# A fused transformer layer on one core: transposes of the identity put into TensorE's waits at both ends

### What does this kernel compute?

```python
def reference(x, ln1_g, ln1_b, Wq, Wk, Wv, Wo, ln2_g, ln2_b, Wf1, Wf2, ffn_w):
    x = x + 0.5 * layernorm(x) @ sign(ffn_w).T          # first sign layer
    y = layernorm(x)
    h = layernorm(y) * ln1_g + ln1_b
    Q, K, V = phi(h @ Wq), phi(h @ Wk), h @ Wv          # phi = elu + 1, 16 heads
    S, z = cumsum(K^T V over rows), cumsum(K over rows) # causal linear attention
    y = y + concat((Q S) / max(Q z, 1e-6)) @ Wo
    y = y + gelu((layernorm(y) * ln2_g + ln2_b) @ Wf1) @ Wf2
    x = x + y
    return x + 0.5 * layernorm(x) @ sign(ffn_w).T       # second sign layer
```

### Which lines change?

A helper `keep_busy(n)` issues n transposes of the 128x128 identity into the first 128 columns of the PSUM bank `av[1]`, at points of the prologue and the tail where nobody reads them. It waits for no semaphore and raises none. There are 36 of them in the prologue (12 + 2x1 + 14 + 2x4) and 50 in the tail (24 + 8 + 2 + 16).

```diff
+            def keep_busy(n):
+
+                for _ in range(n):
+                    pe.transpose(av[1][:, 0:P], ident[:], ident[:])
+
+            keep_busy(12)
             for g in range(2):
                 pe.wait_ge(rows_set["ffn1"], (g + 1) * NH)
                 turned_half((pr_k, pr_q)[g], rows["ffn1"], g).then_inc(head_rows_turned, 1)
+                keep_busy(1)
             pe.wait_ge(signT_set, 1)
             for g in range(2):
                 pe.wait_ge(head_u_set, g + 1)
                 sign_ffn_half(sc[g], g).then_inc(head_ffn_filled, 1)
+            keep_busy(14)
             for g in range(2):
                 pe.wait_ge(rows_set["ln1"], (g + 1) * NH)
                 turned_half((mx, ks)[g], rows["ln1"], g).then_inc(head_xn_turned, 1)
+                keep_busy(4)
...
                 last.then_inc(tail_wo_filled, 1)
+            keep_busy(24)
             for g in range(2):
                 pe.wait_ge(rows_set["ln2"], (B - 1) * NC + (g + 1) * NH)
                 turned_half(sc[g], rows["ln2"], g).then_inc(tail_ln2_turned, 1)
+                keep_busy((8, 2)[g])
...
                 last.then_inc(tail_wf2_filled, 1)
+            keep_busy(16)
             for g in range(2):
                 pe.wait_ge(rows_set["ffn2"], (B - 1) * NC + (g + 1) * NH)
                 turned_half(sc[g], rows["ffn2"], g).then_inc(tail_rows_turned, 1)
```

### Where does the old version spend its time?

How to read it: one execution, slowest core, us unless ns; L and a number is a source line. 1 busy time by engine, 2 the same in 40 slices (tenths; PEclk the granted TensorE clock), 3 DMA queues, 4 the chain that set the end, 5 groups by cost and what they waited for, 6 DMA issues and landing times.

```text
span 570.5 us, 19380 instructions
## 1 busy us (share of the span) xinstructions
PE 534.3 (94%) x8557; PEld 455.9 (80%) x8557; DVE 371.2 (65%) x1053; ACT 313.8 (55%) x619; POOL 79.6 (14%) x129
## 2 busy tenths in 40 slices
PE   3999999999999999999999999999999999999964
PEld 2688889787887889877897878878898788987864
DVE  5589656956486745958459565786549684484632
ACT  3666554765457563664647555476536747275330
POOL 4303000300021000300003000130003100010021
PEclk9999999999999999999999999999999999999977
DMA  6000000001000010000000010000100000000000
GB/s 202 24 5 2 22 1 3 3 2 39 3 2 2 1 40 2 2 2 26 16 2 2 2 40 2 2 2 3 38 2 2 3 3 20 2 2 3 21 0 20
DMA packets 12003, 8.12 MB, mean 14 GB/s; under 512 B 1552, under 2 KB 11408, under 8 KB 11920
## 3 DMA queue, kind: packets, MB, share of 16 engines
q1 hardware_dynamic: 7696, 4.92, 3.0%
q10 hardware_dynamic: 4224, 1.97, 1.3%
HBM read 4.79 MB, written 2.10 MB: 12 GB/s over the span
## 4 chain that ended last, share of the span: by engine, by line
PE 80%; ACT 8%; DVE 8%; issue 1%; POOL 1%; DMA 0%; ACTq 0%; SPq 0%; POOLq 0%; DVEq 0%
PE avs L557 11%; PE pr_k L431 9%; PE mx L400 9%; PE sc L523 8%; PE pr_q L431 6%; PE ks L484 5%; PE mx L422 4%; PE sc L431 4%; PE avs L431 3%; PE ks L505 3%; PE avs L540 3%; PE pr_k L491 3%; PE mx L380 3%; PE mx L387 3%; DVE probs L934 2%; PE mx L411 2%
## 5 line engine op out<-in xcount | busy, mean ns | idle before, releaser
L918 DVE SCALAR_TENSOR_TENSOR kT<-e_k,r_k 128x512 f32<-128x512 f32 x64 | 46.6, 729 | 67.3 <-ACT r_k L757 67.1
L934 DVE TENSOR_TENSOR probs<-sc,causal 128x512 f32<-128x512 f32 x128 | 82.3, 685 | 4.6 <-PE sc L523 3.0
L794 ACT ACTIVATE oT<-ks 128x512 f32<-128x512 f32 x63 | 37.8, 600 | 80.8 <-PE ks L484 80.8
L557 PEld LDWEIGHTS avs<-v_aug,probs 128*64 128x64 f32 x2048 | 65.6, 137 | 12.1 <-issue 9.3
L557 PE MATMUL avs<-v_aug,probs 128*64 128x65 f32 x2048 | 74.6, 225 | 0.1
L523 PEld LDWEIGHTS sc<-qT,kT 64*64 64x64 f32 x2048 | 48.7, 133 | 13.4 <-issue 9.9
L523 PE MATMUL sc<-qT,kT 64*64 64x128 f32 (+1 forms) x2048 | 59.3, 253 | 0.0
L756 ACT ACTIVATE e_k<-pr_k 128x512 f32<-128x512 f32 x64 | 38.3, 599 | 32.6 <-PE pr_k L431 32.0
L400 PE MATMUL mx<-wo_sb,oT 128*128 128x128 f32 x448 | 52.3, 275 | 0.0
L400 PEld LDWEIGHTS mx<-wo_sb,oT 128*128 128x128 f32 x448 | 51.7, 192 | 0.6
L918 DVE SCALAR_TENSOR_TENSOR qT<-e_q,r_q 128x512 f32<-128x512 f32 x64 | 43.8, 685 | 6.2 <-ACT r_q L762 6.2
(11 more groups left out here) (184 smaller groups left out, 1052.6 us busy)
## 6 DMA issues: line engine op xcount, KB each, us to landing
out<-x SPq DMA_DIRECT2D x16, 64.0 KB, 2.1
x_in<-in_L_attn_x ACTq DMA_DIRECT2D x15, 64.0 KB, 2.5
x_in<-in_L_attn_x ACTq DMA_DIRECT2D x7, 128.0 KB, 2.4
out<-x SPq DMA_DIRECT2D x7, 128.0 KB, 1.8
w_raw<-in_L_attn_Wv SPq DMA_DIRECT2D x1, 512.0 KB, 3.8
w_raw<-in_L_attn_Wk SPq DMA_DIRECT2D x1, 512.0 KB, 4.5
w_raw<-in_L_attn_Wq SPq DMA_DIRECT2D x1, 512.0 KB, 5.3
wo_sb<-in_L_attn_Wo SPq DMA_DIRECT2D x1, 512.0 KB, 7.2
```

The costliest lines, as they stand in the source:

```text
L557: last = pe.matmul(av_rows[r, e, c, 0:HEAD + 1], probs[:, e, c, r], v_aug[:, c, p, e, 0:HEAD + 1], start=False, stop=(c == NC - 1), skip_g ...
L918: dve.scalar_tensor_tensor(to[:, p % 2, :], e[:], 1.0, r[:], ALU.min, ALU.add).then_inc(phi_set, 1)
L934: dve.tensor_tensor(probs[:, e, :, :].rearrange("p (m n) t -> p m n t", n=2), sc[e][:].rearrange("p (m n t) -> p m n t", n=2, t=P), causal ...
```

### What were the times without the change?

| | |
|---|---|
| time, median of 3 runs | 570.48 us (570.25 to 571.4) |
| the profiled execution, its own time | 572.29 us |
| its span in the profile | 570.5 us |
| TensorE matmul busy | 534.3 us, 94% of the span |
| VectorE busy | 371.2 us, 65% |
| ScalarE busy | 313.8 us, 55% |
| GpSimd busy | 79.6 us, 14% |
| TensorE's share of the chain of waits that ended last | 80% |

### Did it help?

About level: a run takes 0.41% less time than it did.

The changed kernel takes 569.49 us, the median of 8 runs (568.81 to 569.99). The kernel before, run beside it and earlier, has a median of 571.44 us over 8 runs (570.25 to 573.09). The two medians stand 1.95 us apart; the ratio of the runs is given as 0.9959, with a 95% interval of 0.9946 to 0.9971, which is some 2.3 us less, 1.7 to 3.1 by the interval. The gain is clear of noise, and small. The profiled execution of the changed kernel took 568.99 us and has a span of 567.2 us, 3.3 us less than the one before.

What follows compares the result with a forecast made beforehand. TensorE was taken to bound the kernel, waiting at half clock where the change acts. Gains of 2.3, 0.9 and about 0.5 us, less 0.2 for fillers, gave -3.5, 567.0, stated as 567.2; range 566.1 to 571.9.

Steps and rivals of the forecast that it cites:

- The clock falls in the wait and comes back only after the up-projection: Tail, wait behind the out-projection: clock falls from 2.4 to 1.2 GHz and returns only after the up-projection.
- The tail gains 2.3 us, less up to 0.2 for fillers ahead of real work: Tail: 32 down passes end near 558.1 instead of 560.37, 2.3 us; fillers straight ahead of real work cost 0.2.
- The last transposes and sign matmuls gain 0.9: End of the kernel: with the clock held, the last transposes and sign matmuls should give 0.9 us more.
- The prologue gains 0.5: Prologue: an earlier clock gives about 0.5 us, by estimate from the durations.
- The sum of -3.5, and 567.0 from it: Whole kernel: tail, last stage and prologue gains, less filler cost, give -3.5 us, 567.0.
- The way to the other side: transposes do not raise or hold the clock, 571.8 us: Prologue and tail: clock not raised or held, fillers delay second transpose pair and up-projection, 571.8 us; slower 0.28.

### Why the prediction came out as it did

The main cause of the measured gain is TensorE's clock in the tail. Without the fillers the granted clock falls to 0.50, which is 1.2 GHz, while TensorE waits for the layer norm behind the last out-projection, and the up-projection runs at half speed. With the fillers it stays at 1.00, which is 2.4 GHz. That it is the clock, and not just the filled wait, is shown by fillers of 8 columns in place of 128: they kept TensorE busy as long, the clock fell to 0.50 all the same, and the tail took 14.76 us. From the start of the last out-projection group to the end of the down-projection the tail took 14.62 us in the profiled execution before, and takes 12.70 in that of the changed kernel. With the tail's fillers alone the kernel took 569.66 us, as good as the whole change (569.49), and with only the 24 transposes behind the out-projection 569.57, the tail again at 12.70.

The prediction was 567.2 us, within 566.1 to 571.9, with 0.52 for faster. The direction and the range held. The gain was forecast at 3.3 us; timed it was 2.3 (1.7 to 3.1). Point by point:

- **The clock falls in the wait and comes back only after the up-projection.** So it was in the trace that was read. It is not so in every run: with the fillers of the prologue alone, the profiled execution had the clock back within the up-projection, and its tail took 13.69 us.
- **The tail gains 2.3 us, less up to 0.2 for fillers ahead of real work.** Measured 1.92. That the GeLU table load would let through only 0.25 us was exact: the first GeLU moved from 8.40 to 8.15 us behind the last out-projection group. From its end to the end of the 32 down passes it took 3.95 us instead of the forecast 3.6. The two fillers straight ahead of the up-projection were off the path: with them or without, the first GeLU came 8.15 or 8.14 us behind the out-projection group, as the table load sets it.
- **The last transposes and sign matmuls gain 0.9.** Measured 0.79 (5.53 to 4.74).
- **The prologue gains 0.5.** Measured 0.92 in the trace (16.09 to 15.17). An idle wait of VectorE for the sign matmuls, 0.50 us, had closed as well, and the estimate names no such wait. The input came 0.16 us later in that execution (first statistics at 4.74 and not 4.58), so the loop started 0.76 earlier by the trace's own time.
- **The sum of -3.5, and 567.0 from it.** The trace bears out the sum: 0.92 + 1.92 + 0.79 less the late input, and the last sign matmul ends 3.41 us earlier. That it comes so close is partly luck, as 0.4 us too little in the prologue stands against 0.3 too much in the tail and the end. The step that failed is the subtraction from 570.48. The 3.5 us were read off one execution that itself took 572.29 us; the timed runs of then took 570.25 to 571.4. Part of the loss seen in the trace was most likely not in those runs; their own clocks are not known, but two of the three times, 570.25 and 570.48, are those of the later runs that kept a clock of 0.996. Taken from its own execution, the sum gives 568.8, and the profiled execution of the changed kernel took 568.99. In later runs of the kernel before, 16 of 21 had a mean clock of 0.982 to 0.988 and took 571.75 to 572.34 us, while 4 had 0.996 and took 570.22 to 570.48. Against these last the changed kernel gains only about 0.9 us (569.49 against a middle of 570.42), against the others about 2.7 (middle about 572.2). With the fillers all eight runs stand at 0.997 to 0.999.
- **The way to the other side: transposes do not raise or hold the clock, 571.8 us.** They do both: in the prologue the clock rose after transposes alone, a pair of them falling from 0.69 to 0.44 us before the first matmul behind them had run. The price of that way was sound, though, in the prologue: it put the second pair of transposes there some 0.9 us later. With fillers of 8 columns in the same waits, which did not raise the clock in the prologue or hold it in the tail, that pair started 0.88 us later, counted from the first statistics. The kernel was slower than before, 573.37 us, ratio 1.0014 (1.0003 to 1.0026), some 0.8 us where 1.3 were priced.

On that last point the Trainium skill ("TensorE: Matmul & The Clock Gate", Part 4: PE-mode transpose) says that the fast clock does not engage for transposes. These float32 transposes of 128 columns differ: the pair went from 0.69 to 0.44 us behind nothing but transposes, and 24 of them kept the granted clock at 1.00 through the wait. The measurement decides.

Two things stay open. The prologue's share in the timed runs: with its fillers alone the ratio was 0.9988 (0.9977 to 1.0), and at like clocks its runs lie some 0.7 us under the kernel before (571.4 at 0.987 against 572.2 at 0.982 to 0.988, in the middle), but the whole change is not measurably better than the tail's fillers alone (569.49 and 569.66 us). And whether the 26 other fillers of the tail make the good case surer than the 24 do: one run of four with the 24 alone took 571.13 us at a clock of 0.990, and none of thirteen with all 50 went below 0.993.

### What carries over to other kernels?

Where TensorE waits a few microseconds between dense stages, compare the duration of one and the same instruction on both sides of the wait; if it grows as here (a pair of transposes from 0.44 to 0.69 us), harmless work in that wait can pay. Here transposes of 128 columns served, and matmuls of 8 columns in the same places did not. Size the fillers so that they end before the awaited data even at half clock, put them behind the last real work, and test whether the first group alone is enough. Before subtracting a loss that one trace shows, compare that execution's own time and clock with the other runs: a loss that varies from run to run is worth its mean, not what one trace shows.

### What did the runs show of the hardware that was not expected?

- Transposes alone (all but three of them of the identity) brought TensorE to 2.4 GHz in the prologue: a pair of transposes at 7.41 us took 0.69, the next, at 8.41, 0.44. Without the fillers the clock rose there only at about 20.4 us.
- A TensorE that the profile shows as busy can still lose its clock: with fillers of 8 columns in the tail's waits it was busy 2.00 us of 2 at a granted clock of 1.00, then 1.89 of 2 while the clock averaged 0.69, and then 1.77 of 2 at 0.50.
- The profile's granted clock read 1.00 at the start of every kernel here, while a pair of transposes took 0.63 to 0.69 us there, and takes 0.69 at a granted clock of 0.50 in the tail.
- One kernel, unchanged, fell into groups by clock: 570.22 to 570.48 us at 0.996 and 571.75 to 572.34 at 0.982 to 0.988. The Trainium skill ("TensorE: Matmul & The Clock Gate", Part 1: The HAM clock gate) says that the point at which the clock changes varies from run to run for the same kernel. The mean clocks of these runs agree, and here that is worth some 1.7 us of 572.
